# Ratio attention: ScalarE squares 5 units of 16 behind their own roots, GpSimd 11, instead of 8 and 8 behind pairs of roots

## The chip, the cores and the metric

The kernel runs on one core of a Trainium2 chip. The metric is the device time of one execution in microseconds (us), from the first to the last instruction and what little lies around them. Five engines run side by side, each working through its own instructions in order and waiting for the others on semaphores: TensorE (PE in the profile, its weight loads PEld), VectorE (DVE), ScalarE (ACT), GpSimd (POOL) and SyncE (SP), which issues the DMAs.

## What is computed

The model is one attention without softmax, then two layers of window attention and a gated MLP, with layer norms and gates around them. Only the first attention matters here. For 16 heads of 16 channels, over 4096 tokens:

```python
q = jax.nn.elu(q) + 1
k = jax.nn.elu(k) + 1
rot_q = apply_rope(q)
rot_k = apply_rope(k)
attn_num = jnp.einsum('bhid,bhjd->bhij', rot_q, rot_k)
attn_denom = jnp.einsum('bhid,bhjd->bhij', q, k)
attn_weights = attn_num / attn_denom
out = jnp.einsum('bhij,bhjd->bhid', attn_weights, v)
```

Every pair of tokens of every head needs a numerator, a denominator and a division: 16 x 4096 x 4096 of each.

## The kernel before, in words

The function `ratio_attention` works through 128 **bodies**, one for each head and each chunk of 512 query tokens. A body is 32 **tiles** of 128 keys by 512 queries, and two tiles make a **unit**, so it has 16 units, numbered 0 to 15. Four tiles (two units) make a **quad**, numbered 0 to 7 in the body; in quad q stand units 2q and 2q+1.

The division is a product with the reciprocal, and the reciprocal is the square of the reciprocal square root. So a unit goes through these steps:

- TensorE makes the two denominator tiles (`den`, line 542, two matmuls) into one of two buffers of `ps_d`, unit u into buffer u % 2.
- ScalarE takes the **root** of both at once (`rsqrt`, line 610, 128x1024, `Abs_reciprocal_sqrt`) into `y`, which has 8 places.
- The **square** of `y` in place: on ScalarE (line 619) for the units in `ACT_SQ`, on GpSimd (line 524) for those in `POOL_SQ`. Each waits for the count of finished roots, `rsqrt_done`.
- TensorE makes the numerator of one tile (`numerator`, line 548) into one of three buffers of `ps_n`.
- VectorE multiplies numerator and square into `wt` (line 647), tile by tile, in order.
- TensorE multiplies four finished tiles with the values (`values`, line 555) into `ps_o`, which VectorE copies out once in a body (line 635).

TensorE's order inside a quad is written out by hand: numerator 4q, the denominators of unit 2q+3, numerators 4q+1 and 4q+2, the denominators of unit 2q+4, numerator 4q+3, then the values of the quad before. The denominators thus run three to four units ahead. Their waits, in the words of the code:

```python
pe.wait_ge(rsqrt_done, n * UNITS + (u - 1 + RS0))
```

which lets the denominators of unit u start when the root of unit u-2 has emptied the buffer; and numerator t waits until VectorE has used tile t-3. In quad 6 the denominators are those of the next body's unit 0, and an extra wait for that head's loaded data stands in front.

ScalarE's order before the change is: root of an even unit u, root of u+1, square of u; so it squares units 0, 2, 4 and so on, and GpSimd 1, 3, 5 and so on. Once in every 16 bodies GpSimd also copies the values of the next two heads into `v_pair` (line 531, the **staging**), ahead of its square of unit 5; TensorE's values in quad 1 of that body wait for it.

Of the kernel before, what the change touches and what calls it, by code (L numbers as in the profile page):

```python
# [6 lines left out]
ACT = mybir.ActivationFunctionType  # L7
# [21 lines left out]
UNITS = TILES // 2  # L29
YRING = 8  # L30
# [4 lines left out]
QUADS = TILES // GROUPS  # L35
COPY_AT = 5
STAGE_AT = 5
ACT_SQ = (0, 2, 4, 6, 8, 10, 12, 14)
POOL_SQ = tuple(u for u in range(UNITS) if u not in ACT_SQ)


# [387 lines left out]
def ratio_attention(nc, a, v_all, parts, groups_out):  # L429
# [3 lines left out]
    with ExitStack() as t:  # L433
        def sb(name, shape, dt=F32):
            return t.enter_context(nc.sbuf_tensor(name, shape, dt))

        def sem(name):
            return t.enter_context(nc.semaphore(name))
# [5 lines left out]
        y = sb("y", [P, YRING, 2, CH])  # L444
# [9 lines left out]
        rsqrt_done = sem("rsqrt_done")  # L454
        sq_act, sq_pool = sem("sq_act"), sem("sq_pool")
# [6 lines left out]
        RS0, W0, AV0, STORED0 = 2, 2 * YRING, WRING - GROUPS, 16 * GROUPS + ONE  # L462
# [8 lines left out]
        def sq_wait(eng, n, u):  # L471
            if u in POOL_SQ:
                eng.wait_ge(sq_pool, n * len(POOL_SQ) + POOL_SQ.index(u) + 1)
            else:
                eng.wait_ge(sq_act, n * len(ACT_SQ) + ACT_SQ.index(u) + 1)

        @block.sync
        def _(sp):
            def load_head(row, at):
                for (dst, f, qk, order) in ((qf, 0, 0, QPART), (kf, 0, 1, KPART), (qr, 1, 0, QPART), (kr, 1, 1, KPART)):  # L480
                    for g, part in enumerate(order):
                        rows = parts[part][2 * (2 * f + qk):2 * (2 * f + qk) + 2].rearrange("m p n -> (m p) n")
                        sp.dma_start(dst[g * E:(g + 1) * E, ds(at, N)], rows[ds(row, E), :]).then_inc(head_loaded, 16)

            def store(m, row, par, col):

                sp.wait_ge(out_copied, m + 2)
                for g in range(GROUPS):
                    at = (2 * g + par) * E
                    sp.dma_start(groups_out[g, ds(row, E), ds(col, CH)], osb[at:at + E, :]).then_inc(out_stored, 16)  # L490

            def head(h, par, load_next):
                row, nxt = sp.snap(h * E), sp.snap(h * E + E)
                if load_next:

                    sp.wait_ge(num_done, h * (NC * TILES) + 1)
                    sp.wait_ge(head_loaded, h * (16 * LOADS) + 16 * LOADS)
                    load_head(nxt, (1 - par) * N)
                else:

                    sp.wait_ge(head_loaded, 16 * LOADS * H)
                    sp.sem_inc(head_loaded, 16 * LOADS)
                with sp.Fori(0, NC) as ic:
                    store(h * NC + ic, row, par, sp.snap(ic * CH))

            load_head(0, 0)
            with sp.Fori(0, H // 2 - 1) as h2:
                for par in range(2):
                    head(h2 * 2 + par, par, True)
            with sp.Fori(H // 2 - 1, H // 2) as h2:  # L510
                for par in range(2):
                    head(h2 * 2 + par, par, par == 0)
            sp.wait_ge(out_stored, 16 * GROUPS * BODIES + STORED0)
# [87 lines left out]
        @block.scalar  # L601
        def _(act):
            act.preload_act_table(ACT.Abs_reciprocal_sqrt)
            act.sem_inc(rsqrt_done, RS0)

            def rsqrt(n, u):
                act.wait_ge(den_done, n * UNITS + (u + 1))

                act.wait_ge(w_ready, n * TILES + (2 * (u - YRING) + 2 + W0))
                nc.scalar.activation(y[:, u % YRING], ps_d[:, u % 2], ACT.Abs_reciprocal_sqrt).then_inc(rsqrt_done, 1)  # L610

            with act.Fori(0, BODIES) as n:
                for u in range(0, UNITS, 2):
                    rsqrt(n, u)
                    rsqrt(n, u + 1)
                    for q in (u, u + 1):
                        if q in ACT_SQ:
                            act.wait_ge(rsqrt_done, n * UNITS + (q + 1 + RS0))
                            nc.scalar.activation(y[:, q % YRING], y[:, q % YRING], ACT.Square).then_inc(sq_act, 1)  # L619

            act.wait_ge(rsqrt_done, BODIES * UNITS + RS0)
            act.sem_inc(rsqrt_done, AHEAD - 2)
# [884 lines left out]
```

## Time and profile before

| what | value |
|---|---|
| time, median of 3 runs | 5372.07 us (5367.35 to 5372.88) |
| the profiled execution's own time | 5370.53 us |
| its span, first to last instruction | 5368.7 us |
| ratio attention, first root to last multiply | 321.8 to 3282 us of the span |
| busy share over the span: PE, DVE, ACT, POOL | 90%, 75%, 71%, 44% |

The profile is of one execution. An engine is called busy while an instruction of it is under way; since matmuls are pipelined, a busy PE need not be a full one. Times of the trace count from the start of the span.

### The profile page before, as it was taken

Reading aid. Unit: us, or ns where it says so; the run is one execution under the profiler, and the core shown is the slowest. Engines: PE = TensorE matmul, PEld = TensorE weight load, DVE = VectorE, ACT = ScalarE, POOL = GpSimd, SP = SyncE. Lnnn points to the kernel's source line nnn. Section 1 sums busy time; section 2 is a strip of 40 time slices with the busy share of each in tenths; the row PEclk is TensorE's granted clock in tenths of the full one; section 3 lists DMA queues with packets and bytes.
Section 4 is the critical chain, followed back from the end, with each engine's and each line's share of the span. In section 5 each row is a group of like instructions: output and inputs, shape, how many; then the busy total and the mean of one; then the engine's idle time right before and its main releaser. Section 6 shows DMA issues by size and latency. Waiting matters only on the chain. (4 is left out here: it accounts for less than half of the span.)

```text
span 5368.7 us, 100528 instructions
## 1 busy us (share of the span) xinstructions
PE 4851.4 (90%) x24814; PEld 1980.8 (37%) x24814; DVE 4032.9 (75%) x6006; ACT 3832.8 (71%) x4949; POOL 2348.3 (44%) x1506
## 2 busy tenths in 40 slices
PE   6769999999999999999999997688878988887798
PEld 3312222222222222222222222355554435555443
DVE  4758888888888888888888886677774237777523
ACT  3569999999999999999999995344443224444322
POOL 1346666666666666666666663122121002122100
PEclk9979999999999999999999998888888998888899
DMA  3441012012202210120222002200000000000000
GB/s 102 145 74 24 10 29 29 7 27 29 29 6 29 28 22 13 29 29 6 29 29 29 6 6 99 69 3 3 3 3 17 0 21 3 3 3 3 17 0 31
DMA packets 104982, 140.72 MB, mean 26 GB/s; under 512 B 41900, under 2 KB 78336, under 8 KB 98816
## 3 DMA queue, kind: packets, MB, share of 16 engines
q1 hardware_dynamic: 104960, 140.47, 12.8%
q8 instruction: 9, 0.15, 0.0%
q14 instruction: 13, 0.11, 0.0%
HBM read 94.26 MB, written 46.14 MB: 26 GB/s over the span
## 5 line engine op out<-in xcount | busy, mean ns | idle before, releaser
L647 DVE TENSOR_TENSOR wt<-ps_n,y 128x512 f32<-128x512 f32 x4096 | 2541.8, 682 | 396.5 <-PE ps_n L548 349.1
L524 POOL TENSOR_TENSOR y<-y 128x1024 f32<-128x1024 f32 x1024 | 1940.3, 1895 | 1035.6 <-ACT y L610 1034.6
L610 ACT ACTIVATE y<-ps_d 128x1024 f32<-128x1024 f32 x2048 | 2065.6, 1020 | 56.8 <-PE ps_d L542 42.3
L548 PE MATMUL ps_n<-qr,kr 96*128 x4096 | 1397.4, 382 | 0.0
L542 PE MATMUL ps_d<-qf,kf 96*128 (+1 forms) x4102 | 1228.8, 381 | 4.7 <-ACT y L610 0.3
L555 PE MATMUL ps_o<-wt,v_pair 128*32 128x512 f32 x8200 | 1092.5, 605 | 3.7 <-POOL v_pair L531 1.8
L619 ACT ACTIVATE y<-y 128x1024 f32<-128x1024 f32 x1024 | 1073.2, 1048 | 0.0
L548 PEld LDWEIGHTS ps_n<-qr,kr 96*128 x4096 | 395.8, 97 | 1240.7 <-issue 930.5
L1069 ACT ACTIVATE wa_pr<-wa_sm,wa_nmx 128x256 f32<-128x256 f32 x512 | 253.9, 497 | 452.6 <-DVE wa_nmx L1145 452.6
L542 PEld LDWEIGHTS ps_d<-qf,kf 96*128 (+1 forms) x4102 | 397.3, 97 | 484.4 <-issue 293.6
L941 POOL TENSOR_TENSOR wa_u<-wa_u,wa_vs 128x256 f32<-128x256 f32 x66 | 48.1, 730 | 1051.9 <-DVE wa_vs L1109 1051.9
L966 PE MATMUL wa_ps_p<-w_qkv_l,wa_hst 128*128 128x512 f32 x792 | 380.7, 618 | 12.0 <-POOL wa_hst L931 12.0
L992 PE MATMUL wa_ps_t<-ident,wa_pr 128*128 128x128 f32 x1024 | 176.6, 328 | 234.3 <-DVE wa_pr L1151 234.3
L1320 ACT ACTIVATE mlp_ge<-mlp_ps_g,b 128x512 f32<-128x512 f32 x96 | 65.9, 687 | 388.4 <-PE mlp_ps_g L1258 388.4
L1355 DVE SCALAR_TENSOR_TENSOR mlp_hm<-mlp_ps_a,b,mlp_ge 128x512 f32<-128x512 f32 x96 | 71.9, 749 | 341.2 <-PE mlp_ps_a L1258 334.0
L555 PEld LDWEIGHTS ps_o<-wt,v_pair 128*32 128x32 f32 x8200 | 161.3, 108 | 356.4 <-DVE wt L647 173.0
L992 PEld LDWEIGHTS wa_ps_t<-ident,wa_pr 128*128 128x128 f32 x1024 | 139.4, 168 | 302.3 <-DVE wa_pr L1151 302.3
L1074 ACT ACTIVATE wa_pT<-wa_ps_t 128x1024 f32<-128x1024 f32 x128 | 131.1, 1024 | 138.6 <-PE wa_ps_t L992 138.6
L1002 PE MATMUL wa_ps_ov<-wa_pT,wa_vv 128*64 128x128 f32 x2048 | 211.2, 387 | 0.4
L966 PEld LDWEIGHTS wa_ps_p<-w_qkv_l,wa_hst 128*128 128x128 f32 x792 | 142.0, 192 | 187.1 <-issue 177.2
L1002 PEld LDWEIGHTS wa_ps_ov<-wa_pT,wa_vv 128*64 128x64 f32 x2048 | 190.3, 202 | 20.2 <-issue 17.7
L1151 DVE TENSOR_TENSOR wa_pr<-wa_pr,wa_rden 128x1024 f32<-128x1024 f32 x128 | 191.2, 1494 | 4.4
(142 smaller groups left out, 4114.6 us busy)
## 6 DMA issues: line engine op xcount, KB each, us to landing
qk_part<-p SPq DMA_DIRECT2D x24, 1024.0 KB, 4.4
value_groups<-osb SPq DMA_DIRECT2D x512, 32.0 KB, 1.6
og<-value_groups SPq DMA_DIRECT2D x32, 512.0 KB, 7.6
qf<-qk_part SPq DMA_DIRECT2D x96, 128.0 KB, 4.4
kf<-qk_part SPq DMA_DIRECT2D x96, 128.0 KB, 7.6
qr<-qk_part SPq DMA_DIRECT2D x96, 128.0 KB, 10.9
kr<-qk_part SPq DMA_DIRECT2D x96, 128.0 KB, 14.0
w_qkv_l<-in_L_ffn_wqkv SPq DMA_DIRECT2D x3, 1536.0 KB, 6.6
```

The costliest lines, as they stand in the source:

```text
L524: nc.gpsimd.tensor_tensor(y[:, r], y[:, r], y[:, r], ALU.mult).then_inc(sq_pool, 1)
L542: mm = nc.tensor.matmul(ps_d[:, u % 2, j, :], kf[:, ds(k_at + (2 * u + j) * P, P)], qf[:, ds(q_at, CH)], start=True, stop=True)
L548: nc.tensor.matmul(ps_n[:, tile % NRING, :], kr[:, ds(k_at + tile * P, P)], qr[:, ds(q_at, CH)], start=True, stop=True).then_inc(num_done, 1)
L555: nc.tensor.matmul(ps_o[32 * g:32 * g + 32, :], v_pair[:, tile, :], wt[:, tile % WRING, :], start=(quad == 0), stop=(quad == QUADS - 1)).t ...
L610: nc.scalar.activation(y[:, u % YRING], ps_d[:, u % 2], ACT.Abs_reciprocal_sqrt).then_inc(rsqrt_done, 1)
L619: nc.scalar.activation(y[:, q % YRING], y[:, q % YRING], ACT.Square).then_inc(sq_act, 1)
L647: nc.vector.tensor_tensor(wt[:, tile % WRING, :], ps_n[:, tile % NRING, :], y[:, u % YRING, tile % 2, :], ALU.mult).then_inc(w_ready, 1)
L966: mm = nc.tensor.matmul(ps_p[:, n, :], hst[:, par, k, :], w[:, k, n * INNER:(n + 1) * INNER], start=(k == 0), stop=(k == DH - 1))
L992: mm = nc.tensor.transpose(ps_t[:, hh // 2, ((hh % 2) * 2 + slot) * P:((hh % 2) * 2 + slot + 1) * P], pr[:, g, hh, slot * P:(slot + 1) * P ...
L1002: mm = nc.tensor.matmul(ps_o[FD * r:FD * r + FD, x, :], vv[:, slot, (2 * x + r) * FD:(2 * x + r + 1) * FD], pT[:, g, r * 2 + xx, slot, :], ...
L1069: nc.scalar.activation(pr[:, g, hh, :], sm[:, g, hh, :], ACT.Exp, bias=nmx[:, g, hh:hh + 1], accum_out=den[:, g, hh:hh + 1]).then_inc(s["e ...
L1151: nc.vector.tensor_tensor(pr[:, g], pr[:, g], bcast(rden[:, g, :], 2, 2 * P), ALU.mult).then_inc(s["probs"], 1)
```

## The change

`ACT_SQ` becomes (1, 4, 7, 10, 13), so ScalarE squares 5 units of a body and GpSimd the other 11: 0, 2, 3, 5, 6, 8, 9, 11, 12, 14, 15. And ScalarE's loop goes unit by unit: the root of u, then, where u is one of its five, the square of u right behind it.

```diff
-ACT_SQ = (0, 2, 4, 6, 8, 10, 12, 14)
+ACT_SQ = (1, 4, 7, 10, 13)
 POOL_SQ = tuple(u for u in range(UNITS) if u not in ACT_SQ)
...
             with act.Fori(0, BODIES) as n:
-                for u in range(0, UNITS, 2):
+                for u in range(UNITS):
                     rsqrt(n, u)
-                    rsqrt(n, u + 1)
-                    for q in (u, u + 1):
-                        if q in ACT_SQ:
-                            act.wait_ge(rsqrt_done, n * UNITS + (q + 1 + RS0))
-                            nc.scalar.activation(y[:, q % YRING], y[:, q % YRING], ACT.Square).then_inc(sq_act, 1)
+                    q = u
+                    if q in ACT_SQ:
+                        act.wait_ge(rsqrt_done, n * UNITS + (q + 1 + RS0))
+                        nc.scalar.activation(y[:, q % YRING], y[:, q % YRING], ACT.Square).then_inc(sq_act, 1)
```

ScalarE at the start of a body, units 0 to 3, before the change (line 610 is a root, 619 a square; the lines between set the counts to wait for):

```order
77 L610 ACTIVATE y<-ps_d 128x1024 [waits w_ready]
78 L607 REGISTER_ALU
79 L609 REGISTER_ALU [waits den_done]
80 L610 ACTIVATE y<-ps_d 128x1024 [waits w_ready]
81 L618 REGISTER_ALU
82 L619 ACTIVATE y<-y 128x1024 [waits rsqrt_done]
83 L609 REGISTER_ALU [waits den_done]
84 L610 ACTIVATE y<-ps_d 128x1024 [waits w_ready]
85 L607 REGISTER_ALU
86 L609 REGISTER_ALU [waits den_done]
87 L610 ACTIVATE y<-ps_d 128x1024 [waits w_ready]
```

The same place with the change (the square is line 618 now):

```order
77 L610 ACTIVATE y<-ps_d 128x1024 [waits w_ready]
78 L607 REGISTER_ALU
79 L609 REGISTER_ALU [waits den_done]
80 L610 ACTIVATE y<-ps_d 128x1024 [waits w_ready]
81 L617 REGISTER_ALU
82 L618 ACTIVATE y<-y 128x1024 [waits rsqrt_done]
83 L607 REGISTER_ALU
84 L609 REGISTER_ALU [waits den_done]
85 L610 ACTIVATE y<-ps_d 128x1024 [waits w_ready]
86 L609 REGISTER_ALU [waits den_done]
87 L610 ACTIVATE y<-ps_d 128x1024 [waits w_ready]
```

In this body's beginning the instructions stand in nearly the same order; but the square in row 82 was that of unit 0, whose root is two activations back, and is now that of unit 1, whose root is the activation just ahead.

GpSimd in the body with the staging, as a difference (line 524 is a square, 531 the staging copy):

```order
 L523 REGISTER_ALU
 L524 TENSOR_TENSOR y<-y 128x1024 [waits rsqrt_done]
+L523 REGISTER_ALU
+L524 TENSOR_TENSOR y<-y 128x1024 [waits rsqrt_done]
 L530 ISA
 L531 ISA [waits av_done]
 L531 COPY v_pair<-v_all 128x1024
```

Two squares (units 1 and 3) stood ahead of the staging; now three do (units 0, 2 and 3). At the end of a body GpSimd's squares were those of units 13 and 15, and the next body began with unit 1; now units 14, 15 and the next body's 0 follow each other.

## Rows read from the trace of the kernel before

**Rows 1.** The page's costliest groups: count, busy us, mean ns, idle before

```profile
L647 DVE TENSOR_TENSOR wt<-ps_n,y 128x512 f32<-128x512 f32 x4096 | 2541.8, 682 | 396.5 <-PE ps_n L548 349.1
L524 POOL TENSOR_TENSOR y<-y 128x1024 f32<-128x1024 f32 x1024 | 1940.3, 1895 | 1035.6 <-ACT y L610 1034.6
```

**Rows 2.** By stretch: busy PE, PEld, DVE, ACT, POOL; granted clock, DMA

```profile
1500.00:2500.00 1000.00, 997.48 (x5546) 297.93 (x5539) 881.75 (x1429) 991.04 (x1040) 658.66 (x349) 1.00 0.15 21
```

**Rows 3.** Timeline, PE: start us, us, line, tiles, count [idle before]

```profile
2002.96 0.39 PE L548 MATMUL ps_n<-qr,kr 96*128 x1
...
2005.83 0.39 PE L548 MATMUL ps_n<-qr,kr 96*128 x1
...
2007.12 0.60 PE L542 MATMUL ps_d<-qf,kf 96*128 x2
...
2008.87 0.39 PE L548 MATMUL ps_n<-qr,kr 96*128 x1
2009.10 0.59 PE L542 MATMUL ps_d<-qf,kf 96*128 x2
...
2009.96 0.59 PE L542 MATMUL ps_d<-qf,kf 96*128 x2
...
2011.70 0.39 PE L548 MATMUL ps_n<-qr,kr 96*128 x1
...
2012.83 0.60 PE L542 MATMUL ps_d<-qf,kf 96*128 x2
2013.27 0.38 PE L548 MATMUL ps_n<-qr,kr 96*128 x1
```

**Rows 4.** Timeline, PE: quad 3 of the next body, and a staging body

```profile
2020.33 0.39 PE L548 MATMUL ps_n<-qr,kr 96*128 x1
...
2021.46 0.60 PE L542 MATMUL ps_d<-qf,kf 96*128 x2
...
1808.76 1.06 PE L555 MATMUL ps_o<-wt,v_pair 128*32 128x512 f32 x8 [0.27 <-POOL v_pair L531]
```

**Rows 5.** Timeline, ACT (x2: two roots back to back)

```profile
2009.81 1.02 ACT L610 ACTIVATE y<-ps_d 128x1024 f32<-128x1024 f32 x1 [0.15 <-PE ps_d L542]
2010.73 1.05 ACT L619 ACTIVATE y<-y 128x1024 f32<-128x1024 f32 x1
2011.67 2.00 ACT L610 ACTIVATE y<-ps_d 128x1024 f32<-128x1024 f32 x2
...
2020.31 1.99 ACT L610 ACTIVATE y<-ps_d 128x1024 f32<-128x1024 f32 x2
```

**Rows 6.** Timeline, ACT: two pairs that wait on themselves, later stages

```profile
3320.52 0.69 ACT L759 ACTIVATE lnv<-ps_s,eps 128x512 f32<-128x512 f32 x1 [2.84 <-PE ps_s L739]
3321.32 0.63 ACT L762 ACTIVATE rstd<-lnv 128x512 f32<-128x512 f32 x1
...
3454.77 0.21 ACT L1054 ACTIVATE wa_lns<-wa_ss 128x16 f32<-128x16 f32 x1
3455.01 0.21 ACT L1057 ACTIVATE wa_rn<-wa_lns 128x16 f32<-128x16 f32 x1
```

**Rows 7.** Timeline, POOL: squares, staging, and a later stage's addition

```profile
2010.91 1.90 POOL L524 TENSOR_TENSOR y<-y 128x1024 f32<-128x1024 f32 x1 [1.14 <-ACT y L610]
...
1805.75 1.90 POOL L524 TENSOR_TENSOR y<-y 128x1024 f32<-128x1024 f32 x1 [0.95 <-ACT y L610]
1807.59 1.04 POOL L531 COPY v_pair<-v_all 128x1024 f32 x1
1808.62 1.90 POOL L524 TENSOR_TENSOR y<-y 128x1024 f32<-128x1024 f32 x1
...
3297.78 3.37 POOL L702 TENSOR_TENSOR o<-og 128x1024 f32<-128x1024 f32 x1 [9.61 <-DMA og<-value_groups]
```

**Rows 8.** Timeline, DVE: a quad's multiplies, and a start behind POOL

```profile
2012.29 2.48 DVE L647 TENSOR_TENSOR wt<-ps_n,y 128x512 f32<-128x512 f32 x4 [0.35 <-PE ps_n L548]
...
3301.18 1.22 DVE L773 TENSOR_TENSOR oT<-o 128x1024 f32<-128x1024 f32 x1 [2.23 <-POOL o L702]
```

## The prediction, made before the changed kernel ran

> **What bounds the kernel now.** The page's costliest groups name the stage first: roots, squares and multiplies of ratio attention, with 1036 us in which GpSimd waits for ScalarE's roots [rows 1]. The table by stretch then shows who is full in the middle of it: in 1000 us PE is busy 997, ACT 991, DVE 882, POOL 659, at a granted clock of 1.00 [rows 2]. ACT looks like the bound and POOL like the place to unload it; but PE is as full, so the timeline has to say which of the two waits.
>
> Take one quad, and let S be the start of its first numerator. In the quad at 2008.87 (quad 7) the next quad starts 2.83 us later, and PE never stops: the first denominator pair stands at S+0.23, the second at S+1.09 [rows 3]. So PE's own floor is 2.83 a quad. ACT's cycle is root to root 0.97 (1.99 for two of 1.02), root to square 0.92, square to root 0.94, together 2.83 as well [rows 5]. Two floors of the same height: taking work from ACT cannot bring a quad below 2.83.
>
> What a body loses today is little. The quad at 2002.96 (quad 5) takes 2.87 and the one at 2005.83 (quad 6) 3.04. In quad 6 the second denominator stands at S+1.29 instead of S+1.09 [rows 3]; the extra wait for the next head's data stands there, and ScalarE's root is not what holds it, as the next paragraph's sum shows. The 0.04 of quads 0, 3 and 5 is the root: in quad 3 (2020.33) the second denominator is at S+1.13 [rows 4], 0.13 after the root begun at 2020.31 ended at 2021.33 [rows 5].
>
> The chain behind it has to be read closely, since the change acts there. There are two buffers, so the second denominator of a quad (unit 2q+4) waits for the root of unit 2q+2. The root of the odd unit 2q+1 starts at S+0.94 of the quad before (2009.81 against 2008.87), 0.71 after its denominators began at 2009.10, with ACT idle ahead of it. Then come the square, at 2010.73, and the even root, 2011.67 to 2012.69; the denominator follows at 2012.83 [rows 3, 5]. In quad 6 the same chain would end at S+1.13, so the 1.29 there is not its doing.
>
> **What the change does to that chain.** Counted per body, ACT loses 3 squares of 1.05 (3.15 us) and POOL gains 3 of 1.90 (5.7 us). Neither sum is on the path: POOL would be busy 11 x 1.90 = 20.9 of some 23 us, ACT 16 x 0.97 and 5 x about 1.1. What counts is where the squares stand.
>
> *Odd squares (1, 7, 13).* Now the square waits for the root directly ahead of it. A square today starts 0.10 before the root ahead ends (2010.73 against 2010.83) [rows 5]; an activation that waits on its predecessor starts 0.03 after its end (3454.77+0.21 to 3455.01) or 0.11 (3320.52+0.69 to 3321.32) [rows 6]. I take 0.03: that pair stands in a loop and waits as this square does. Then from the odd root: 0.94 + 1.02 + 0.03 + 0.94 + 1.02 + 0.14 = S+4.09 for the second denominator of the next quad, which with a quad of 2.83 is its S+1.26. Free, it would stand at S+1.09: a stall of 0.17.
> - Quad 0 (square 1): 2012.96 where it stands at 2012.83 now: +0.13.
> - Quad 3 (square 7): 1.26 where it stands at 1.13 now: +0.13.
> - Quad 6 (square 13): 1.26 is hidden under the 1.29 that stands there anyway: 0. Without this cover it would cost 0.13 more.
>
> *Even squares (4, 10).* Here the root behind the square is that of an odd unit, needed only at S+0.23 two quads on; the chain has more than 1 us to spare. Quad 5, whose root 12 has no square ahead of it any more, loses its 0.04: −0.04. ACT's account of a body is then +0.13 + 0.13 − 0.04 = **+0.22**.
>
> The Trainium skill ("ScalarE: Activation LUTs", What ACT_TABLE_LOAD costs) says that back-to-back ACTIVATEs overlap by about 93 ns. The 0.10 above agrees, and the rule speaks against this change, which breaks the overlap five times in a body; by the lost overlap alone the two stalls would grow by 0.09 each instead of 0.13, and the sum below would end near 5408.
>
> *Three GpSimd squares in a row (14, 15, 0).* Roots come every 0.97 and POOL needs about 1.86 for each: a square runs 1.90, and the next operation starts 0.06 or 0.01 before its predecessor's end (1805.75, 1807.59, 1808.62) [rows 7]; bounds 1.84 and, with no overlap and the 0.08 that a square now waits behind its root (2010.91 against 2010.83), 1.98 [rows 5, 7]. From the start of quad 5: root 13 at 0.94, square 13 at 1.99, root 14 2.93 to 3.95, root 15 from 3.90, root of the next unit 0 from 4.87 to 5.89. POOL: 4.03, 5.89, 7.75, end 9.65. DVE starts 0.03 behind POOL (3297.78+3.37 to 3301.18) [rows 7, 8], so its first multiply of the next quad 0 starts at 9.68. That quad starts at 2.83 + 3.04 + 2.83 = 8.70, and now multiplies from S+0.59 (2012.29 against 2011.70) [rows 3, 8], which would be 9.29. So DVE is 0.39 late. What waits for it is the quad's last numerator, three tiles on: 9.68 + 0.68 [rows 1] + 0.13 (as the values behind the staging, 1807.59+1.04 to 1808.76) [rows 4, 7] = 10.49 or S+1.79; it stands at S+1.57 now (2013.27) [rows 3], at 1.70 with the stall above. **+0.09** in quad 0. The pairs 2,3; 5,6; 8,9; 11,12 find POOL free before them and cost nothing.
>
> *The staging, 8 bodies of 128.* Three squares instead of two stand ahead of the copy. Today the square of unit 3 starts 0.08 behind its root (2011.67+2.00), at S+2.05 of quad 0, and the copy ends 1.84 + 1.04 later, at 4.93. Changed: square 0 ends at 9.65 − 8.70 = 0.95, square 2 starts behind root 2 at 1.20, square 3 at 3.06, the copy ends at 5.94: 1.01 later, while quad 1 itself starts 0.22 later. PE's wait there, 0.27 today [rows 4], grows by 0.8: 8 x 0.8 = **6 us**.
>
> **Sum.** (0.22 + 0.09) x 128 + 6 = 40 + 6 = 46 us. The profiled execution took 5370.5 with a span of 5368.7, so 5417; its time is 1.5 below the median of the runs, which changes nothing at this size. Differences under 0.2% (11 us) are about what measuring this kernel cannot tell from no change.
>
> **Rivals.**
> - *GpSimd steps longer*, 1.98: square 0 is done 0.24 later (two steps), quad 0 loses 0.24 more, 31 us, and the staging some 3 more: 5451. For it: no row shows two squares back to back. Against: every other pair of GpSimd rows in [rows 7] overlaps. 0.15.
> - *The self-wait costs 0.11*, as the pair at 3320 does: 0.08 more in quads 0 and 3, and 0.05 in quad 6, where the cover ends: 0.21 x 128 = 27: 5444. That pair waits on two semaphores, the square on one. 0.10.
> - *GpSimd bound*: the Trainium skill ("GPSIMD Engine Reference", Elementwise — side-by-side cycle accounting) rates it at about half VectorE's speed on such work. As a mechanism here it would need over 2.1 us for a square (23.1 / 11); at 2.2 a body takes 24.2, 1.1 x 128 = 140 more than now: 5511. The 1895 ns of [rows 1], with DVE 88% busy beside it, speak against it. 0.02.
> - *Partly hidden*: one odd stall is covered as in quad 6, the other by half, and square 0 and the staging copy come in time: 0.07 − 0.04 = 0.03 x 128 = 4: 5374. Nothing in quads 0 and 3 like the wait of quad 6 is to be seen that would cover them. 0.06.
> - *Faster*: the stalls do not come, since less ACT work lets ACT run ahead. Then quads 0, 3 and 5 fall to their floor, 3 x −0.04 = −0.12 x 128 = −15: 5355. The place is the second denominator of quads 0 and 3; the case decides if from the odd root's start to it no more than 2.98 passes (2.83 + 1.09 − 0.94) where I sum 3.15. For it: ACT is 99% busy now. Against: the odd root itself cannot start sooner, ACT is seen idle before it [rows 5]. 0.08.
>
> **How the numbers follow.** The forecast has 0.59. Slower by over 0.2%: 0.59 + 0.15 + 0.10 + 0.02 = 0.86, lowered to 0.85 since the whole argument hangs on hundredths; same 0.06; faster 0.08, and the 0.01 taken from slower, 0.09. Range: it leaves out the faster and the partly hidden case below (0.14) and the GpSimd-bound case above (0.02), and holds both rivals of size: 5380 to 5458.
>
> **What the profile would show.** A square 0.03 after its root's end; the second denominator of quads 0 and 3 at S+1.26, that of quad 6 at 1.29, that of quad 5 at 1.09; quad 0 near 3.09, quad 3 at 3.00, quad 5 at 2.83; POOL squares 14, 15, 0 back to back, and the last numerator of quad 0 late by 0.09; ACT's busy time down by 384 x 1.05 = 403 us while the span grows. I am wrong if PE waits elsewhere, if ACT's roots behind odd squares start earlier than 2.9 us after the odd root's quad began, or if a square on GpSimd is no longer 1.9.

## The result and the profile after

The changed kernel takes 5435.1 us (median of 4 runs, 5434.25 to 5438.98), the kernel before 5369.71 us beside it. The ratio is 1.0123, 95% interval 1.0105 to 1.0140: slower, by 65 us, where 46 were forecast. The time lies in the range of 5380 to 5458.

ScalarE and GpSimd did what the change says. In the costliest groups (count, busy us, mean ns of one, idle before) ScalarE's squares fall from 1024 to 640 and GpSimd's rise to 1408; ScalarE's roots now wait 400 us for denominators, where it was 42. The row of GpSimd answers to the one in [rows 1]:

```profile
L524 POOL TENSOR_TENSOR y<-y 128x1024 f32<-128x1024 f32 x1408 | 2633.6, 1893 | 404.7 <-ACT y L610 369.6
L610 ACT ACTIVATE y<-ps_d 128x1024 f32<-128x1024 f32 x2048 | 2001.7, 1016 | 406.3 <-PE ps_d L542 399.7
...
L618 ACT ACTIVATE y<-y 128x1024 f32<-128x1024 f32 x640 | 678.1, 1060 | 20.8
```

The same 1000 us by stretch (PE, PEld, DVE, ACT, POOL), against [rows 2]: ACT is down from 991 to 868, and PE too from 997 to 986. With the one engine unloaded, the other, which was as full, waits more:

```profile
1500.00:2500.00 1000.00, 986.00 (x5435) 292.59 (x5428) 868.53 (x1400) 868.40 (x892) 874.73 (x470) 1.00 0.15 21
```

PE's timeline from quad 5 of a body on, to be held against [rows 3, 4]:

```profile
2016.20 0.39 PE L548 MATMUL ps_n<-qr,kr 96*128 x1
...
2019.03 0.39 PE L548 MATMUL ps_n<-qr,kr 96*128 x1
...
2020.51 0.60 PE L542 MATMUL ps_d<-qf,kf 96*128 x2 [0.23 <-issue]
...
2022.25 0.39 PE L548 MATMUL ps_n<-qr,kr 96*128 x1
...
2025.08 0.39 PE L548 MATMUL ps_n<-qr,kr 96*128 x1
...
2026.36 0.60 PE L542 MATMUL ps_d<-qf,kf 96*128 x2
2026.80 0.38 PE L548 MATMUL ps_n<-qr,kr 96*128 x1
...
2028.11 0.39 PE L548 MATMUL ps_n<-qr,kr 96*128 x1
...
2033.87 0.39 PE L548 MATMUL ps_n<-qr,kr 96*128 x1
...
2035.14 0.60 PE L542 MATMUL ps_d<-qf,kf 96*128 x2
...
2039.71 0.39 PE L548 MATMUL ps_n<-qr,kr 96*128 x1
```

Quad 5 (2016.20) takes 2.83, quad 6 (2019.03) 3.22, quad 7 2.83, quad 0 (2025.08) 3.03. The second denominator stands at S+1.48 in quad 6, S+1.28 in quad 0 and S+1.27 in quad 3 (2033.87). A plain body takes 23.51 us (one quad 5 to the same quad of the next, 2016.20 to 2039.71) instead of 23.08. In the kernel before the same stretch goes from 2002.96 [rows 3] to this row:

```profile
2026.04 0.39 PE L548 MATMUL ps_n<-qr,kr 96*128 x1
```

On ScalarE the square stands 0.03 behind its root (2017.14 + 1.02, 2018.19), and the even root behind it, root 14 here, starts at 2019.16 and ends at 2020.18:

```profile
2017.14 1.02 ACT L610 ACTIVATE y<-ps_d 128x1024 f32<-128x1024 f32 x1 [0.85 <-PE ps_d L542]
2018.19 1.06 ACT L618 ACTIVATE y<-y 128x1024 f32<-128x1024 f32 x1
2019.16 1.92 ACT L610 ACTIVATE y<-ps_d 128x1024 f32<-128x1024 f32 x2
```

From that end to the denominator at 2020.51 it is 0.33, where other denominators follow their root after 0.14. What TensorE's queue does meanwhile is to be seen in the list of line 542 in 2020.0 to 2020.7 (minimum/median/maximum ns): register operations, of which those of 144 and 48 ns stand between the wait and the first matmul, the third behind it. The code has the next body's addresses computed there. The second line is the same list in the kernel before, for a denominator that follows its root after 0.14 (2012.83 in [rows 3]): one of 46 ns ahead of each matmul.

```profile
L542 PEldq FUSED_REGOPS  x3: 48/52/144, 2020.2 to 2020.5; - x3
...
L542 PEldq FUSED_REGOPS  x2: 46/46/46, 2012.7 to 2012.9; - x2
```

In a body with the staging, GpSimd runs squares 2 and 3 in a row, then the copy, and PE's values wait 1.14 for it instead of 0.27 [rows 4], 0.87 more; such a body takes 24.63 instead of 23.33:

```profile
1837.07 3.75 POOL L524 TENSOR_TENSOR y<-y 128x1024 f32<-128x1024 f32 x2 [0.46 <-ACT y L610]
1840.76 1.04 POOL L531 COPY v_pair<-v_all 128x1024 f32 x1
```

```profile
1841.92 1.07 PE L555 MATMUL ps_o<-wt,v_pair 128*32 128x512 f32 x8 [1.14 <-POOL v_pair L531]
```

So (23.51 − 23.08) x 128 = 55 us and 8 x 0.87 = 7 us make 62 of the 64.4 by which the span grew.

### The profile page after: what moved, and what is told of

It is laid out like the page before. It is cut to its first block and busy times, and to the rows that moved or that the text cites. A ratio compares the mean times of both kernels' runs of the same rounds, so it can differ in the third digit from the quotient of the medians.

```text
span 5433.1 us, 101808 instructions
## 1 busy us (share of the span) xinstructions
PE 4890.3 (90%) x24814; PEld 1993.6 (37%) x24814; DVE 4047.2 (74%) x6006; ACT 3522.3 (65%) x4565; POOL 3041.4 (56%) x1890
## 5 line engine op out<-in xcount | busy, mean ns | idle before, releaser
L524 POOL TENSOR_TENSOR y<-y 128x1024 f32<-128x1024 f32 x1408 | 2633.6, 1893 | 404.7 <-ACT y L610 369.6
L610 ACT ACTIVATE y<-ps_d 128x1024 f32<-128x1024 f32 x2048 | 2001.7, 1016 | 406.3 <-PE ps_d L542 399.7
L618 ACT ACTIVATE y<-y 128x1024 f32<-128x1024 f32 x640 | 678.1, 1060 | 20.8
L1073 ACT ACTIVATE wa_pT<-wa_ps_t 128x1024 f32<-128x1024 f32 x128 | 131.1, 1024 | 139.0 <-PE wa_ps_t L991 139.0
```

Source lines behind the costliest of these rows:

```text
L524: nc.gpsimd.tensor_tensor(y[:, r], y[:, r], y[:, r], ALU.mult).then_inc(sq_pool, 1)
```

## The experiments

The theory after this profile, the **position theory**: the time goes to the even root behind an odd square, since it is the root that TensorE's second denominator waits for; and quad 6 is no exception, but the worst case, because the wait there has register work behind it. The rivals: the eleven squares on GpSimd cost the time; issuing the roots one by one costs it; or, as the prediction had it, quad 6 stands at the wait for the next head's data by itself. All runs stand beside the kernel before, which took 5371 to 5372 us.

**Square 14 instead of 13 on ScalarE.**

```diff
-ACT_SQ = (1, 4, 7, 10, 13)
+ACT_SQ = (1, 4, 7, 10, 14)
```

> The changed kernel with ScalarE's last square moved from unit 13 to 14, so still 5 on ScalarE and 11 on GpSimd. Position theory: quad 6 in the changed kernel (3.23 us against 2.83) waits for root 14, which stands behind square 13, and TensorE needs another 0.34 us after that root; with square 14 in place of 13 root 14 comes 1.1 us earlier, quad 6 falls to 2.83, quads 0 and 3 keep their 3.02: a body of 23.1 instead of 23.51, about 5375 to 5385 us with a staging body that stays at +1.1. Rival, the prediction's own reading (quad 6 stands at its extra wait for the head's data by itself): quad 6 stays at 3.03 or more and the time above 5405. Rival that eleven squares on GpSimd cost the time: 5430 as the changed kernel.

5382.1 us, ratio 1.0019 (1.0009 to 1.0028). One unit moved gives back 53 of the 65 us with eleven squares on GpSimd as before. PE's timeline of quads 6, 7 and 0:

```profile
2016.10 0.39 PE L548 MATMUL ps_n<-qr,kr 96*128 x1
...
2017.19 0.59 PE L542 MATMUL ps_d<-qf,kf 96*128 x2
...
2018.93 0.39 PE L548 MATMUL ps_n<-qr,kr 96*128 x1
...
2021.76 0.39 PE L548 MATMUL ps_n<-qr,kr 96*128 x1
...
2023.03 0.60 PE L542 MATMUL ps_d<-qf,kf 96*128 x2
```

Quad 6 takes 2.83 and its second denominator stands at S+1.09: neither the wait for the head's data nor the register work costs anything there once root 14 comes early. Quad 0 keeps its S+1.27 behind square 1. The move also breaks up GpSimd's three squares 14, 15, 0; but in the changed kernel no numerator of quad 0 was late by them (0.44 from 2026.36 to 2026.80, as after other denominators).

**Five even squares.**

```diff
-ACT_SQ = (1, 4, 7, 10, 13)
+ACT_SQ = (0, 4, 6, 10, 14)
```

> The changed kernel with ScalarE's five squares at even units only: 0, 4, 6, 10, 14. Position theory: behind an even square stands the root of an odd unit, which is needed late, so no denominator waits; every quad but quad 1 (2.92 to 2.95) takes 2.83, a body 22.76, the staging as before or a little more: 5325 to 5340 us, faster than both kernels. Prediction's reading of quad 6 (extra wait stands by itself, 0.2): 23.0, 5355. Rival that unloading ScalarE onto GpSimd or issuing one by one is what costs: 5400 or more.

5338.79 us, ratio 0.9942 (0.9925 to 0.9958): faster than both kernels. The change's loop and its split of five and eleven stay; only the places differ, so neither the eleven squares on GpSimd nor the issue one by one explains why the changed kernel is slower. No second denominator waits any more (quad 6 again):

```profile
1986.03 0.39 PE L548 MATMUL ps_n<-qr,kr 96*128 x1
...
1987.12 0.59 PE L542 MATMUL ps_d<-qf,kf 96*128 x2
...
1988.86 0.39 PE L548 MATMUL ps_n<-qr,kr 96*128 x1
...
2157.05 1.06 PE L555 MATMUL ps_o<-wt,v_pair 128*32 128x512 f32 x8 [1.34 <-POOL v_pair L531]
```

A body takes 22.75. What is left above 2.83 a quad is mainly quad 1, 2.93 as in the kernel before, and in 8 bodies the staging, 1.34, behind the squares 1, 2 and 3.

**The odd set in the loop of before.** `ACT_SQ = (1, 4, 7, 10, 13)` alone, with the roots in pairs.

> The loop of before (roots in pairs) with the changed kernel's five units 1, 4, 7, 10, 13: only the set of units is changed. Position theory: an odd square stands behind its own root in either loop, so the time is that of the changed kernel within 3 us, 5430 to 5438. Rival that issuing the roots one by one costs the time: at or below before, 5335 to 5375.

5432.29 us, ratio 1.0113 (1.0096 to 1.0130), the time of the changed kernel. For this set the order of issue makes no difference; what made the kernel slower is the set of units.

**The eight even units in the changed loop.**

```diff
-ACT_SQ = (1, 4, 7, 10, 13)
+ACT_SQ = (0, 2, 4, 6, 8, 10, 12, 14)
```

> The changed kernel's loop (roots one by one, a square right behind its own root) with the eight even units of before: only the order is changed. Theory: each of eight squares waits for its own root, so ScalarE's cycle in a quad grows from 2.83 to 0.97 + 1.05 + 0.94 = 2.96; it becomes the bound, a body of 23.7: 5445 to 5460. Rival that the wait on its own root is hidden: 5370, as before.

5401.54 us, ratio 1.0059 (1.0042 to 1.0076). The direction holds, the size does not: ScalarE's cycle is 2.91, not 2.96, since two roots that wait for nothing follow each other at 0.90 (1.92 for the two), not at the 0.97 read off [rows 5], where the second root had waited a little.

```profile
2018.93 1.06 ACT L618 ACTIVATE y<-y 128x1024 f32<-128x1024 f32 x1
2019.89 1.92 ACT L610 ACTIVATE y<-ps_d 128x1024 f32<-128x1024 f32 x2
2021.84 1.06 ACT L618 ACTIVATE y<-y 128x1024 f32<-128x1024 f32 x1
```

**The next body's addresses taken ahead of the wait, in the kernel before and in the changed one.** Two registers are filled at the start of the body:

```diff
                 q_nx, k_nx = nxt * CH, (nxt // NC) * N
+                rq, rk = pe.alloc_register("q_next"), pe.alloc_register("k_next")
+                pe.reg_mov(rq, q_nx)
+                pe.reg_mov(rk, k_nx)
+                q_nx = pe.snap(rq, min_val=0, max_val=(2 * NC - 1) * CH)
+                k_nx = pe.snap(rk, min_val=0, max_val=N)
```

> The kernel before, with the query and key offsets of the next body put into two registers at the start of the body, so that TensorE has one register instruction instead of two behind the wait for root 14 in quad 6. Theory: quad 6's 3.03 is that root (S+1.13) and the register work behind it (0.20 more than elsewhere), and not the wait for the head's data; with the work taken ahead quad 6 falls to about 2.87, 0.16 in a body, 20 us: 5345 to 5355 us. Rival (the prediction's reading): the wait for the head's data holds quad 6, nothing changes: 5365 to 5375.

5358.17 us, ratio 0.9975 (0.9965 to 0.9985). PE's timeline of quad 6, ScalarE's of its roots, and the list of line 542 in that stretch:

```profile
2000.99 0.39 PE L548 MATMUL ps_n<-qr,kr 96*128 x1
...
2002.09 0.60 PE L542 MATMUL ps_d<-qf,kf 96*128 x2
...
2003.84 0.39 PE L548 MATMUL ps_n<-qr,kr 96*128 x1
```

```profile
2000.92 2.03 ACT L615 ACTIVATE y<-ps_d 128x1024 f32<-128x1024 f32 x2
```

```profile
L542 PEldq FUSED_REGOPS  x2: 46/53/60, 2002.0 to 2002.1; - x2
```

Quad 6 falls from 3.04 to 2.85, and the denominator follows its root (2000.92 + 1.02) after 0.15 instead of 0.34. The wait for the head's data is untouched by the edit: the 0.2 was register work behind the root's wait. The time falls by 13, less than the 16 to 26 of the expectation: quad 1 got 0.09 longer (3.02). Why, was not tried.

> The changed kernel with the same edit. Theory: its quad 6 falls from 3.23 to about 3.02 (root 14 behind square 13 still costs 0.17), but then the three GpSimd squares 14, 15, 0, which quad 6's long wait had covered, are late by the predicted 0.09 at the last numerator of quad 0: a body 0.11 to 0.2 shorter than 23.51, 5410 to 5421 us. Rival: the squares in a row cost nothing: 0.2, 5409 or less, quad 0 stays at 3.02. Rival, nothing changes in quad 6: 5435.

5432.9 us, ratio 1.0115 (1.0097 to 1.0133): the total has not moved beyond the noise (changed kernel 5435.1), so the expected 5410 to 5421 missed. The parts are there, though. From PE's timeline, quad 6 to quad 0:

```profile
2039.66 0.39 PE L548 MATMUL ps_n<-qr,kr 96*128 x1
...
2040.95 0.60 PE L542 MATMUL ps_d<-qf,kf 96*128 x2
...
2042.70 0.39 PE L548 MATMUL ps_n<-qr,kr 96*128 x1
...
2045.70 0.39 PE L548 MATMUL ps_n<-qr,kr 96*128 x1
...
2046.82 0.59 PE L542 MATMUL ps_d<-qf,kf 96*128 x2
2047.34 0.39 PE L548 MATMUL ps_n<-qr,kr 96*128 x1
...
2048.65 0.39 PE L548 MATMUL ps_n<-qr,kr 96*128 x1
```

Quad 6 is 3.04 instead of 3.22, the second denominator at S+1.29. And now the last numerator of quad 0 stands 0.52 behind the second denominators where two matmuls need 0.43: late by the 0.09 forecast for the three GpSimd squares in a row. Quad 7 has grown to 3.00: unit 15, the second of the three, is late too, and the first numerator of the next body waits for it (32 tiles do not divide by three buffers, so it waits for tile 30). Quad 6 gives back 0.18; quad 7 takes 0.17 of it again and quad 1 another 0.09 (3.02, as in the edit of the kernel before), while quad 0 is 0.08 shorter (2.95). With quad 6 shorter by 0.18, GpSimd's lateness shows in quads 7 and 0; the 0.09 of quad 1 is the edit's, as in the kernel before.

**Two squares ahead of the staging.**

```diff
-ACT_SQ = (1, 4, 7, 10, 13)
+ACT_SQ = (0, 2, 4, 8, 12)
```

> The changed kernel with ScalarE's squares at 0, 2, 4, 8, 12: even units only, and just two GpSimd squares (1 and 3) ahead of the staging copy, as in the kernel before, instead of three. Theory: a body as in the even kernel 0, 4, 6, 10, 14 (22.75), the staging body back from +1.3 to about +0.3: 8 us less than that kernel, 5325 to 5333. Rival: the staging's place does not matter, 5335 to 5342; or the runs of three GpSimd squares (5, 6, 7; 9, 10, 11; 13, 14, 15) cost up to 0.1 each: 5350 or more.

5370.26 us, ratio 0.9996 (0.9986 to 1.0006). The staging came out as the theory says, 0.31, but the rival is right as well, and by more than its 0.1: quad 6 loses 0.16 and quad 7 0.14 (a body of 23.07), each behind a run of three GpSimd squares.

```profile
2010.68 0.39 PE L548 MATMUL ps_n<-qr,kr 96*128 x1
...
2011.92 0.60 PE L542 MATMUL ps_d<-qf,kf 96*128 x2
...
2013.67 0.39 PE L548 MATMUL ps_n<-qr,kr 96*128 x1
...
2016.64 0.39 PE L548 MATMUL ps_n<-qr,kr 96*128 x1
...
2183.18 1.06 PE L555 MATMUL ps_o<-wt,v_pair 128*32 128x512 f32 x8 [0.31 <-POOL v_pair L531]
```

In quad 6 it is not the root this time: root 14, the second of the two here, ended at 2010.81, 1.11 ahead of the denominator. VectorE waited for GpSimd's square of unit 11, the third of its run, and the numerator ahead of the denominators waited for VectorE:

```profile
2008.89 1.92 ACT L610 ACTIVATE y<-ps_d 128x1024 f32<-128x1024 f32 x2
...
2009.94 3.81 DVE L646 TENSOR_TENSOR wt<-ps_n,y 128x512 f32<-128x512 f32 x6 [0.22 <-POOL y L524]
```

Behind that numerator's wait stands the register work of quad 6. The list of line 548 in 2016.2 to 2016.7 has the same register work behind the wait of the next body's first numerator:

```profile
L548 PEldq FUSED_REGOPS  x2: 48/96/144, 2016.3 to 2016.5; - x2
```

A unit that comes 0.15 to 0.3 late thus seems harmless where the wait is followed by a matmul, and shows where register work follows it. In the kernel with 0, 4, 6, 10, 14 the runs of three end in quads 1, 4 and 6; units 9 and 13 come 0.30 late, and nothing shows. That this is why is read from the timeline and was not tried by itself.

**Six even squares.**

```diff
-ACT_SQ = (1, 4, 7, 10, 13)
+ACT_SQ = (0, 2, 4, 6, 10, 14)
```

> The changed kernel with ScalarE's squares at 0, 2, 4, 6, 10, 14: even units, six of them, two GpSimd squares ahead of the staging copy, and the runs of three GpSimd squares (7, 8, 9 and 11, 12, 13) where the even kernel 0, 4, 6, 10, 14 has them. Theory: the quads of that kernel (22.75 a body), since in the kernel with eight single squares four quads in a row with a square had still cost nothing; staging +0.3 instead of +1.3, so 8 us less than it: 5325 to 5335. Rival: a sixth square makes ScalarE late in quad 3 or 4: 5345 or more.

5334.72 us, ratio 0.9931 (0.9914 to 0.9948): the lowest time of all, though its interval overlaps that of 0, 4, 6, 10, 14. It is 4 us less than that kernel, where 8 were expected: the staging body falls from 24.06 to 23.22, but half of the plain bodies take 22.80 instead of 22.75.

**Five even squares in pairs.** The loop of before with `ACT_SQ = (0, 4, 6, 10, 14)`.

> The loop of before (roots in pairs) with the even kernel's five units 0, 4, 6, 10, 14. Theory: in pairs the square of an even unit stands between the odd root and the next even root, so the root chain of before (S+1.13 for the second denominator, 0.04 a quad, and 0.20 in quad 6 where square 10 or 12 no longer delays it) comes back only behind the quads that hold a square; quads 1, 3, 4 and 6 lose 0.04, quad 0 as well: a body 22.8 to 22.95, 5342 to 5362. Rival: the order of issue does not matter at all for even units: 5335 to 5341; or unloading to GpSimd gives nothing in pairs: 5365 or more.

5352.45 us, ratio 0.9966 (0.9954 to 0.9979), a body of 22.87. So what issuing one by one is worth depends on the set: 14 us less with these five (5352.45 against 5338.79), nothing with 1, 4, 7, 10, 13, and 30 us more with the eight even units (5401.54 against 5371). And unloading ScalarE alone, with the loop as it was, saves 19 us if the right units go.

## Why the prediction was right or wrong, by its own steps

- *Two floors of the same height, so taking work from ScalarE cannot bring a quad below 2.83*: right as to the quad: 2.83 is the shortest in every run. ScalarE's floor is lower, though: its 2.83 holds a root to root of 0.97 with a wait in it, and with the 0.90 of roots that wait for nothing it is about 2.76, an estimate (0.90 + 0.92 + 0.94). Nor does it follow that unloading cannot pay: the hundredths above the floor can go, as the five even squares show (19 us in the loop of before).
- *Odd squares, quads 0 and 3, S+1.26*: right, 1.28 and 1.27; the square stands the 0.03 behind its root that was taken.
- *Even squares cost nothing, quad 5 loses its 0.04*: right, 2.83 in quad 5.
- *Quad 6, "hidden under the 1.29 that stands there anyway: 0"*: wrong, and the step that made the sum too small. The prediction put the 1.29 down to the wait for the next head's data and argued that the root's chain would end at S+1.13. But quad 5 ahead of it is 0.04 longer, so the chain ends at S+1.09 there, and the way from the root's end to the denominator is not 0.14 but 0.34, as more register operations stand behind the wait: 1.09 + 0.20 = 1.29. It was the root all along. The kernel before shows it on a second look: ScalarE's roots ahead of the denominator at 2007.12 of [rows 3], and the list of line 542 in 2006.8 to 2007.3.

```profile
2005.76 2.03 ACT L610 ACTIVATE y<-ps_d 128x1024 f32<-128x1024 f32 x2
```

```profile
L542 PEldq FUSED_REGOPS  x3: 48/52/144, 2006.8 to 2007.1; - x3
```

  The first of the two roots ends at 2006.78, 0.34 ahead of 2007.12. So the lateness behind square 13 came on top of the 1.29: S+1.48, 0.19 x 128 = 24 us. The moved square and the addresses taken ahead both show it. The prediction had named a price for a missing cover, 0.13, and by its own sign (PE waits elsewhere) it is here that it was wrong.
- *Three GpSimd squares in a row, 0.09 in quad 0*: in the changed kernel 0. VectorE does wait for square 0 and starts at S+0.79 in quad 0 instead of S+0.59, 0.20 late and not 0.39, since quad 6's longer wait had given GpSimd 0.19 more; the last numerator follows the second denominators after 0.44, unhindered.

```profile
2025.87 2.48 DVE L646 TENSOR_TENSOR wt<-ps_n,y 128x512 f32<-128x512 f32 x4 [0.55 <-POOL y L524]
```

  Where quad 6 was shortened to the prediction's own 3.04, the 0.09 appeared, but with 0.17 in quad 7 behind unit 15, which the term did not have, and with less left of the root's stall in quad 0. That quads 7 and 0 together then lose 0.09 (5.95 instead of 5.86) is the forecast size by another path, so in part luck.
- *The staging, 0.8 in each of 8 bodies*: 0.87.
- *Sum*: 0.31 forecast for a body, 0.43 measured: 0.19 too little in quad 6, 0.09 too much in quad 0, and hundredths. 40 + 6 became 55 + 7. The two errors go against each other, and the time lies in the range because that was stretched to 5458 for two rivals that did not come, longer GpSimd steps and a longer self-wait; it had no room set aside for quad 6. So that the range holds it is luck in part.
- *The rival "faster"* did not come, and the profile shows why in the words it was given: 3.17 us pass from the odd root's start in quad 7 (2023.19) to the denominator (2026.36), above the 2.98 that would decide for it. *GpSimd's steps* were short: two squares in 3.75, so 1.86 each, as taken, and not 1.98; *the self-wait* was 0.03 and not 0.11.
- ScalarE's busy time over the span fell by 310 us (3832.8 to 3522.3), not by 403, although the squares by themselves fell by 395 (1073.2 to 678.1): time in which a square overlaps its neighbours counts once in the engine's busy time, and there is less of it now.

## What to carry to other kernels

Where two engines feed each other through a ring of two buffers, ask not only how much an engine has to do, but which of its instructions stands directly ahead of the one that the other waits for: five squares make this kernel 1.2% slower at units 1, 4, 7, 10, 13 and 0.6% faster at 0, 4, 6, 10, 14. Before an idle stretch is called cover for something else, measure from the end of the suspected producer to the start of the waiting instruction and compare with the same distance elsewhere; a longer distance can be work of the waiting engine's own queue, and that adds to lateness instead of hiding it. Address work that stands behind a wait is worth taking ahead of it where that wait is the last to end: it gave 13 us in the kernel before, and nothing clear of noise in the changed one, where GpSimd's lateness took its place.

## What the runs showed of the hardware that was not expected

- Register operations on TensorE's queue behind a semaphore lie on the path: 0.34 us from the root's end to the matmul with operations of 144 and 48 ns between, 0.14 with one of 46 ns; with the addresses taken ahead 0.15.
- Two GpSimd squares in place follow each other at 1.86 us with 1.89 for one, beside a VectorE that is 87% busy; in all kernels here the mean of one stayed at 1893 to 1895 ns.
- Roots with nothing to wait for follow each other at 0.90 us with 1.02 for one, an overlap of 0.12. The Trainium skill ("ScalarE: Activation LUTs", What ACT_TABLE_LOAD costs) puts the overlap of back-to-back ACTIVATEs at about 93 ns; here it is a little more at the roots.
- An activation that waits on the one directly ahead starts 0.03 us after its end, at each of the five squares of a body. A square that did not have to wait started 0.10 before the end of the root ahead of it [rows 5], so the wait costs 0.13.
